# Layer-norm tiles transposed by transposing DMA transfers instead of TensorE in a three-stage transformer layer

## What was changed

`dma_turn` is a transposing transfer issued from the sync queue. The first layer norm of tiles 5 to 16 and all of the third go straight from the row-major tile to `xnTa` or `xnTc` by one such transfer of 512 KB a tile, with no TensorE transpose and no ScalarE copy. Those of the second are stored row-major to `xn2d` and loaded to `xn2T` by one transposing transfer a tile, where one plain transfer loaded a group of two or three. Tiles 0 to 4 keep the turn on TensorE. The two buffers `xn2s` become two more of the pool `xna`, and the second block takes the column blocks of its two-tile part all before those of its one-tile part.

```diff
@@ -93,6 +93,13 @@
         self.wait(eng, *tokens)
         sem.n += 16
         self.queue[eng].append(("op", lambda e: e.dma_start(dst, src), sem, 16))
+        return (sem, sem.n)
+
+    def dma_turn(self, sem, dst, src, *tokens):
+
+        self.wait("sync", *tokens)
+        sem.n += 16
+        self.queue["sync"].append(("op", lambda e: e.dma_start_transpose(dst, src), sem, 16))
         return (sem, sem.n)
 
     def flush(self):
@@ -161,8 +168,8 @@
     dy = nc.dram_tensor("y", [NQ * 128, D], F32, kind="ExternalOutput")
     x1d = nc.dram_tensor("x1d", [NQ * 128, D], F32, kind="Internal")
     x2d = nc.dram_tensor("x2d", [NQ * 128, D], F32, kind="Internal")
-
     xn2d = nc.dram_tensor("xn2d", [NT * 128, D], BF16, kind="Internal")
+
     od = nc.dram_tensor("od", [NQ * 128, D], BF16, kind="Internal")
 
     ctx = ExitStack()
@@ -192,8 +199,7 @@
     Ua = at("Ua", 81920, 8192, BF16)
     Xa = [at(f"Xa{s}", 98304 + 8192 * s, D, F32) for s in range(7)]
     xnTa = at("xnTa", 155648, 6 * D, BF16)
-    xn2s = [at(f"xn2s{s}", 180224 + 4096 * s, D, BF16) for s in range(2)]
-    xna = [at(f"xna{s}", 188416 + 4096 * s, D, BF16) for s in range(3)]
+    xna = [at(f"xna{s}", 180224 + 4096 * s, D, BF16) for s in range(5)]
     hTa = [at(f"hTa{s}", 200704 + 768 * s, 384, BF16) for s in range(3)]
     zta = [at(f"zta{s}", 203008 + 1024 * s, 512, BF16) for s in range(2)]
     zTa = [at(f"zTa{s}", 205056 + 1024 * s, 512, BF16) for s in range(3)]
@@ -335,6 +341,12 @@
                     dst[:, o:o + 1024], pT[:, bank * 1024:(bank + 1) * 1024]), done, *tokens)
                 tbank["ended"][bank] = end
             self.xn.give(b, done)
+            return end
+
+        def turn_dma(self, sem, b, tok, dst, place, tokens):
+
+            end = p.dma_turn(sem, view(dst, place * D, (128, 16), (1, 128)), b[:, :], tok, *tokens)
+            self.xn.give(b, end)
             return end
 
     class Layer:
@@ -521,7 +533,6 @@
 
     first = Layer(lambda e: (W1a[e], 0), W1atok, Va, Vatok, Ua, Uatok, xnTa, hTa, zta, zTa, banks5)
     norm = Norm(Pool(xna))
-    xn2_pool = Pool(xn2s)
 
     place = {t: t for t in range(5)}
     for i, t in enumerate(range(5, NT)):
@@ -557,8 +568,11 @@
     def ln1_turn(t):
         if t not in norm_b:
             flush_ln()
-        xnT_tok[t] = norm.turn(*norm_b[t], xnTa, place[t],
-                               [first.v_done[place[t]]] if t in before else [])
+        free = [first.v_done[place[t]]] if t in before else []
+        if t < 5:
+            xnT_tok[t] = norm.turn(*norm_b[t], xnTa, place[t], free)
+        else:
+            xnT_tok[t] = norm.turn_dma(S(f"tx{place[t]}"), *norm_b[t], xnTa, place[t], free)
 
     def ln2(t, then=None):
         stat[t] = norm.stats(xa(t), x_add[t])
@@ -572,13 +586,12 @@
                 then()
         pending.append(apply)
 
-    def ln2_turn(t):
+    def ln2_store(t):
         if t not in ln2_b:
             flush_ln()
-        b, free = xn2_pool.take()
-        end = norm.turn(*ln2_b[t], b, 0, free)
-        xn2_tok[t] = p.dma("sync", S(f"sxn{t % 2}"), rows(xn2d, t), b[:, :], end)
-        xn2_pool.give(b, xn2_tok[t])
+        b, tok = ln2_b[t]
+        xn2_tok[t] = p.dma("sync", S(f"sxn{t % 5}"), rows(xn2d, t), b[:, :], tok)
+        norm.xn.give(b, xn2_tok[t])
 
     def added_a(blk):
         t0 = BLOCKS[blk][0][0]
@@ -641,15 +654,14 @@
     for t in range(3):
         ln2_load(t, 7 + t)
     flush_ln()
-    items = [(0, e) for e in range(14)] + [(1, e) for e in range(14)]
-    items += [(s, e) for e in (14, 15) for s in (0, 1)]
+    items = [(s, e) for s in (0, 1) for e in range(16)]
     hooks = at_hooks([
-        (4, call(ln2_turn, 0)), (7, call(ln2_turn, 1)), (9, call(ln2_turn, 2)),
+        (4, call(ln2_store, 0)), (7, call(ln2_store, 1)), (9, call(ln2_store, 2)),
         (9, call(ln1_half, 7)), (10, call(ln2_load, 3, 10)), (10, flush_ln),
         (11, call(ln1_act, 7)), (11, call(ln1_half, 8)), (13, call(ln1_turn, 7)),
         (13, call(ln2_load, 4, 11)), (13, flush_ln), (17, call(ln1_act, 8)),
-        (18, call(ln2_turn, 3)), (20, call(ln1_turn, 8)), (22, call(ln1_half, 9)),
-        (23, call(ln2_turn, 4)), (26, call(ln1_act, 9)), (27, call(ln1_half, 10)),
+        (18, call(ln2_store, 3)), (20, call(ln1_turn, 8)), (22, call(ln1_half, 9)),
+        (23, call(ln2_store, 4)), (26, call(ln1_act, 9)), (27, call(ln1_half, 10)),
         (29, call(ln1_turn, 9)), (31, call(ln1_act, 10))])
     run_items(1, items, hooks)
     vu_a(1, at_hooks([(("v", 1), call(ln1_turn, 10))]))
@@ -666,10 +678,10 @@
     xn2T_tok = {}
 
     def load_xn2T(g, *tokens):
-        a, n = GROUPS[g]
-        src = bass.AP(xn2d, a * 128 * D, [[D, 128], [128 * D, n], [1, D]])
-        xn2T_tok[g] = p.dma("sync", S(f"lxn{g}"), view(xn2T, a * D, (D, n), (1, D)), src,
-                            *[xn2_tok[t] for t in range(a, a + n)], *tokens)
+        for t in range(GROUPS[g][0], sum(GROUPS[g])):
+            tok = p.dma_turn(S(f"lxn{t}"), view(xn2T, t * D, (128, 16), (1, 128)), rows(xn2d, t),
+                             xn2_tok[t], *tokens)
+            xn2T_tok.setdefault(g, []).append(tok)
 
     kq_end = {}
     q_end = {}
@@ -682,7 +694,7 @@
         a, n = GROUPS[g] if kind != "q" else QGROUPS[g]
         w = n * 128
         i, bank, ended = banks4.next()
-        p.wait("tensor", slab_tok[(kind, pr)], xn2T_tok[g], ended)
+        p.wait("tensor", slab_tok[(kind, pr)], *xn2T_tok[g], ended)
         if kind == "v":
             t = a + k
             for c in range(16):
@@ -733,7 +745,7 @@
         pairs = []
         for i, t in enumerate(prev):
             pairs.append(((0, 0, 3)[i], call(free_then, t)))
-            pairs.append((3 + 2 * i, call(ln2_turn, t)))
+            pairs.append((3 + 2 * i, call(ln2_store, t)))
         for i, t in enumerate(nxt):
             pairs.append(((5, 7, 9)[i], call(ln1, t)))
             pairs.append((9 + 2 * i, call(ln1_turn, t)))
@@ -913,11 +925,11 @@
                     if n == 3:
                         ln2(16)
                         flush_ln()
-                        ln2_turn(14)
+                        ln2_store(14)
                     if n == 5:
-                        ln2_turn(15)
+                        ln2_store(15)
                     if n == 6:
-                        ln2_turn(16)
+                        ln2_store(16)
                         mask_corners()
                         load_xn2T(5, last_v)
                         for q, t in (("k", 14), ("q", 15), ("v", 16)):
@@ -1018,7 +1030,8 @@
     def ln3_turn(t):
         if t not in norm_c_b:
             flush_ln()
-        xnTc_tok[t] = norm_c.turn(*norm_c_b[t], xnTc, place_c[t], [v_done_c.get(place_c[t])])
+        xnTc_tok[t] = norm_c.turn_dma(S(f"tc{place_c[t]}"), *norm_c_b[t], xnTc, place_c[t],
+                                      [v_done_c.get(place_c[t])])
 
     slot_c = {t: t % 8 for t in range(8, NQ)}
     hooks = at_hooks([(0, call(ln3, 8)), (1, call(ln3, 9)), (3, call(ln3_turn, 8)),
```

## What the kernel has to compute

```python
def _layernorm(x, axis=-1, eps=1e-5):
    m = jnp.mean(x, axis=axis, keepdims=True)
    v = jnp.var(x, axis=axis, keepdims=True)
    return (x - m) / jnp.sqrt(v + eps)

def _L0_ffn_ref(x, U, V, W1, b1, W2, b2):            # K, R = 8, 64
    h = jax.nn.relu(jnp.einsum('bsd,de->bse', x, W1) + b1)
    alpha = jax.nn.softmax(jnp.einsum('bse,ek->bsk', h, W2) + b2, axis=-1)
    vx = jnp.einsum('krd,bsd->bskr', V, x)
    uvx = jnp.einsum('kdr,bskr->bskd', U, vx)
    return jnp.einsum('bsk,bskd->bsd', alpha, uvx)

def _L0_attn_ref(hidden_states, Wq, Wk, Wv, Wo):     # 16 heads of 128
    q = split_heads(hidden_states @ Wq)
    k = split_heads(hidden_states @ Wk)
    v = split_heads(hidden_states @ Wv)
    mask = _block_diagonal_additive_mask(S)          # blocks of 64, |bi-bj| <= 2
    scores = jnp.einsum('bhsd,bhtd->bhst', q, k) * scaling + mask[None, None]
    attn = jax.nn.softmax(scores.astype(jnp.float32), axis=-1).astype(q.dtype)
    out = jnp.einsum('bhst,bhtd->bhsd', attn, v)
    out = out.transpose(0, 2, 1, 3).reshape(B, S, NUM_HEADS * HEAD_DIM)
    return out @ Wo

x = x + 0.5 * _L0_ffn_ref(_layernorm(x), U, V, W1, b1, W2, b2)
x = x + _L0_attn_ref(_layernorm(x), Wq, Wk, Wv, Wo)
x = x + 0.5 * _L0_ffn_ref(_layernorm(x), U, V, W1, b1, W2, b2)
```

## Where the time went without the edit

| what | value |
|---|---|
| time, median of 3 runs | 1895.73 us (1895.36 to 2045.04) |
| profiled execution, time | 1895.31 us |
| its span, slowest core | 1893.5 us (all cores 1884.8 to 1893.5) |
| TensorE matmul busy | 1835.2 us, 97% |
| VectorE, ScalarE, GpSimd busy | 43%, 27%, 5% |
| chain of waits | PE 90%, DMA 4%, DVE 2%, ACT 2% |
| granted TensorE clock, mean | 0.994 to 0.997 of full speed |
| DMA | 180.73 MB, mean 95 GB/s |

### Profiler output for the unedited kernel

The page is one execution under the profiler, slowest core; times in us unless marked ns, Lnnn a source line. Parts: engine busy times, 40 slices in busy tenths (PEclk is TensorE's granted clock), DMA queues, the critical chain, the costliest instruction groups (busy, mean ns, idle before and its releaser), DMA issues.

```text
span 1893.5 us, 37270 instructions; the slowest of 8 cores (1884.8 to 1893.5 us)
## 1 busy us (share of the span) xinstructions
PE 1835.2 (97%) x14388; PEld 1217.9 (64%) x14388; DVE 814.5 (43%) x1514; ACT 512.4 (27%) x1117; POOL 95.4 (5%) x137
## 2 busy tenths in 40 slices
PE   4999899999999999999999999999999999999998
PEld 3867665565777777777677777765444455576556
DVE  4037366426454545545454545544113234143421
ACT  2323542332233333333232333322000121233121
POOL 2001011010000000000000000000000000010000
PEclk9999999999999999999999999999999999999999
DMA  9925133274431040404030130566881473032111
GB/s 211 184 68 198 70 143 133 80 208 140 94 54 35 20 72 8 79 12 79 8 68 21 35 57 8 100 146 176 217 285 46 92 132 116 19 134 90 67 58 55
DMA packets 45454, 180.73 MB, mean 95 GB/s; under 512 B 3936, under 2 KB 20320, under 8 KB 30816
## 3 DMA queue, kind: packets, MB, share of 16 engines
q0 software_dynamic: 12912, 86.02, 23.2%
q1 hardware_dynamic: 30464, 86.52, 12.6%
q10 hardware_dynamic: 1904, 5.81, 1.0%
HBM read 177.84 MB, written 59.24 MB: 125 GB/s over the span
## 4 chain that ended last, share of the span: by engine, by line
PE 90%; DMA 4%; DVE 2%; ACT 2%; issue 1%; POOL 0%; DVEq 0%; ACTq 0%; POOLq 0%; SPq 0%
PE R L700 24%; PE R L367 22%; PE R L690 12%; PE R L956 10%; PE R L419 6%; PE R L451 6%; PE pS L789 3%; PE pS L277 2%; PE pL L816 2%; PE R L831 2%; DMA Ob<-od 2%; DMA W1a<-w 2%; DVE lnb L293 1%; DMA xn2d<-xn2s 1%; DMA y<-Xc 1%
## 5 line engine op out<-in xcount | busy, mean ns | idle before, releaser
L367 PE MATMUL R<-xnTa,W1a 128*128 128x384 bf16 (+2 forms) x2048 | 255.0, 285 | 16.2 <-ACT xnTa L334 8.3
L690 PE MATMUL R<-wvS,xn2T 128*128 128x256 bf16 x2176 | 257.3, 273 | 0.0
L700 PE MATMUL R<-xn2T,wkS 128*128 128x384 bf16 (+1 forms) x1536 | 252.0, 317 | 0.0
L798 ACT ACTIVATE Praw<-pS,att 128x384 f32<-128x384 f32 (+1 forms) x256 | 147.0, 574 | 340.0 <-DVE att L795 327.6
L700 PE MATMUL R<-xn2T,wqS 128*128 128x384 bf16 (+1 forms) x1536 | 238.3, 309 | 0.0
L367 PE MATMUL R<-xnTc,W1c 128*128 128x384 bf16 (+1 forms) x1536 | 230.0, 308 | 0.0
L956 PE MATMUL R<-Wo,Ob 128*128 128x512 bf16 x1024 | 225.3, 382 | 2.8 <-DMA Ob<-od 2.8
L690 PEld LDWEIGHTS R<-wvS,xn2T 128*128 128x128 bf16 x2176 | 206.5, 98 | 29.9 <-issue 7.8
L367 PEld LDWEIGHTS R<-xnTa,W1a 128*128 128x128 bf16 x2048 | 178.3, 100 | 71.8 <-issue 17.5
L700 PEld LDWEIGHTS R<-xn2T,wkS 128*128 128x128 bf16 x1536 | 146.1, 98 | 87.6 <-issue 11.4
L700 PEld LDWEIGHTS R<-xn2T,wqS 128*128 128x128 bf16 x1536 | 146.1, 98 | 79.3 <-issue 11.8
(11 more groups left out here) (77 smaller groups left out, 1574.7 us busy)
## 6 DMA issues: line engine op xcount, KB each, us to landing
x1d<-Xa SPq DMA_DIRECT2D x16, 1024.0 KB, 4.0
y<-Xc SPq DMA_DIRECT2D x16, 1024.0 KB, 4.5
Xa<-x POOLq DMA_DIRECT2D x10, 1024.0 KB, 7.0
xn2d<-xn2s SPq DMA_DIRECT2D x17, 512.0 KB, 5.1
W1a<-w POOLq DMA_DIRECT2D x16, 512.0 KB, 42.9
wkS<-wk POOLq DMA_DIRECT2D x8, 1024.0 KB, 10.6
wqS<-wq POOLq DMA_DIRECT2D x8, 1024.0 KB, 17.0
wvS<-wv POOLq DMA_DIRECT2D x8, 1024.0 KB, 22.3
```

The costliest lines, as they stand in the source:

```text
L367: tok = p.mm(lambda en, c=c: en.matmul(bank[:, 0:w], slot[:, off + c * 128: off + (c + 1) * 128], view(self.xnT, place * D + c * 128, (D, ...
L690: tok = p.mm(lambda e, c=c, o=o: e.matmul(bank[:, 0:256], xn2T[:, o:o + 128], wvS[s][:, c * 256:(c + 1) * 256], start=(c == 0), stop=(c == ...
L700: tok = p.mm(lambda e, c=c: e.matmul(bank[:, 0:w], wS[:, c * 256 + k * 128: c * 256 + (k + 1) * 128], view(xn2T, a * D + c * 128, (D, n), ...
L798: ex = p.op("scalar", lambda e, h=h: e.activation(Praw[b][:, h * 384 + c0:(h + 1) * 384], pS[:, h * 512 + c0: h * 512 + 384], AF.Exp, bias ...
```

## Expected

TensorE was taken to bound the kernel, busy 97% of the span. Turns worth 40 us plus waits of 8 us gave 48 us saved, so 1848 us; 2 us for tile 7 made 1850 us, range 1838 to 1890.

## Measured

Run time went up by 0.94%.

The changed kernel took 1933.1 us at the median of four executions (1914.01 to 1982.77), the kernel before 1896.66 us; the ratio is 1.0094, 95% interval 1.0065 to 1.0123. Nothing was won, a little was lost. The ratio counts only executions within 1.5% of the fastest, here those of 1914.07 and 1914.01 us, and leaves out the profiled one of 1952.13 us, though seven of its eight cores ran at 0.993 to 0.998 of the full clock and only the eighth makes it long.

A forecast was written before the change was run, and what follows sets the result against it.

The forecast's parts named there:

- The gain in TensorE: TensorE queue, all three layer norms: removing the turns of 45 tiles at 0.89 us each saves 40 us.
- some 8 us of waits: TensorE turns waiting for VectorE: 3.1 us of the xna waits and 5.0 us of the xnc waits go.
- tile 7: Second block: this tile alone has little slack for its transposing transfer, so 2 us were added, 1848 to 1850 us.
- The price of a lone transfer: Sync queue: no row prices a transposing transfer; nearest is the plain group load, about 5 to 6 us a tile.
- The strongest counter-case: Fourteen xn2T tiles before the projections: 20 us each, 280 us against 130 available, about 1998 us; slower by over 2%: 0.21.
- The step that failed: First and last stage: at up to about 8 us a tile nearly all transfers hide, being issued tens of us ahead.

## Looking back

### Why the prediction was wrong

Forecast were 1850 us, range 1838 to 1890, and a gain of 46 us; the kernel took 1933.1 us. The main cause is that the transposing transfers of the third layer norm's tiles 8 to 10 run while the weights of the last stage (W1c, then Vc and Uc) are loaded, and on some of the eight cores this holds up the first matmuls of that stage (91.2 us on the slowest core of the profiled execution). With the second and third W1c load held until these three tiles had landed, and nothing else altered, the kernel took 1844.7 us.

- **The gain in TensorE was right.** Forecast were 40 us for 45 turns of 0.89 us and some 8 us of waits, 48 in all. Without the overlap the kernel is 1896.85 - 1844.72 = 52.1 us faster than before. On the slowest core TensorE's busy time fell by 43.5 us, 1835.2 to 1791.6, so a turn was worth about 0.97 us and not 0.89. Its waits for VectorE in the turns fell by 8.1 us, as forecast; all its listed waits together fell by 7.9, 52.8 to 44.9, since a new wait of 6.1 us for tile 7 was made up for by small ones that the sum did not have. That part of the agreement is luck.
- **The price of a lone transfer was right.** It was bounded by the plain load, 5 to 6 us a tile; measured were 4.8 us at the median for `xnTc` (third layer norm) and 6.4 for `xn2T` (second). The Trainium skill, page "Advanced Engine Details and Errata", section "X-Bar Transpose (TRN2)", puts transposing DMAs at the speed of regular ones. Alone, the trace agrees: 4.8 us at the median, where the plain store of the same 512 KB took 5.1.
- **The feared place was harmless.** The strongest counter-case was fourteen `xn2T` tiles at 20 us each ahead of the projections. Those tiles landed in 6.4 us at the median (33.0 at most), and TensorE did not wait for them.
- **The step that failed** is the sentence that, at up to about 8 us a tile, last-stage turns hide because they are "issued tens of us ahead". They were: the first was issued at 1436.47 us on the late core, for matmuls that could have begun at 1491. But the price was wrong for this place: the step took it as a constant and did not ask what else the DMA engines do in that window. Beside W1c a tile took 41.8 us at about one small packet for each bulk packet, and by then the next bulk loads were queued. On the late core a tile landed after 121.5 us. The trace before showed the overlap, though not its price. There tile 8 is turned at 1465.70 us and tiles 9 and 10 at 1476.95 and 1487.38, while the last three W1c loads, Vc and Uc, some 10 MB in all, are issued one after another from 1475.55 to 1528.94:

```profile
1465.70 1.05 PE L277 MATMUL pS<-idb,xnc 128*128 128x128 bf16 x16 [0.73 <-DVE xnc L311]
```

```profile
1475.55 1.17 POOL L95 DMA_DIRECT2D W1c<-w  x1
```

- **A chance was taken as an average.** The stall strikes one to several of eight cores, different ones each time, and the time is the slowest core's. In the first three executions of the changed kernel 17 of 24 cores ran at 1831 to 1856 us; they decide nothing.
- **Tile 7**, for which 2 us were left, costs more: a wait of 6.1 us on the slowest core of the kernel with the held loads.

With those three tiles alone turned by transfers, in the kernel before, the time was 1942.3 us (ratio 1.0232): the stall needs no other part of the change. With them back on TensorE it was 1854.7 us. What stays open is why the stall is so much longer than packet turns explain, with both queues down to 29 GB/s together, and why one core falls into it and the next does not. On a core that escaped, the waiting tiles went through in 3 us between two W1c loads; on the late core there was no such gap; no run varied it by itself. With Vc and Uc loaded in four pieces each, with smaller packets, the kernel took 1884.6 us and a wait of 35.4 us was left: the form of the bulk loads bears on the stall's length, by packet size or by number of loads. No run shows the single DMA engines.

### What to carry to other kernels

A transposing transfer here consists of packets of some 260 bytes, and its time alone (4.8 us a tile) did not tell its time beside a full bulk queue (41.8 us and more): look up in the DMA issues what else is in flight where each one runs, and order the bulk loads behind it by a wait on its landing. That wait turned a loss of 1% into a gain of 2.7% here. When the time is that of the slowest of several cores, read the spans of all cores first; here a stall that spared most cores set the time in three of four executions.

### What was not expected of the hardware

- The sharing harms both sides. Bulk loads of 2 MB that land in 14 to 24 us on one core took 111 to 121 us on another, and the DMA engines, busy throughout by their packets' time, moved 29 GB/s, where on a core that was not late the slices of the same loads ran mostly at 150 to 240.
- An overlap is not enough by itself. With the loads held, tiles 8 to 10 ran alone, but the first tile of the next group ran beside Vc and Uc: from 1502 to 1522 us 212 small packets went beside 246 of the bulk queue, which kept 191 GB/s in all. That tile took 26.6 us, the most of any in the last stage, and no core was late. In the changed kernel, too, the turns beside the first of these W1c loads were as even on a core that escaped as on the one that stalled. What more it takes is not shown.
